# Weighted values as whole-float32 matmuls on TensorE's two column halves, and all expert weights kept split

## The chip, the cores and the metric

The kernel runs on the eight cores of one Trainium2 chip. Each core computes one element of the batch of 8, with no exchange between cores. The metric is the device time in microseconds of the slowest core, median over runs of the same program.

## The reference

Per batch element `x` is 256x128 and `ctx_1024` is 1601x128, all in float32. Two gated residual blocks:

```
x = x + tanh(g_xattn) * attention(layernorm(x), ctx)
x = x + tanh(g_ffn)   * experts(layernorm(x))

attention, 16 heads of 64:
  q = xn Wq + bq;  k = ctx Wk + bk;  v = ctx Wv + bv
  probs = softmax(q k^T / 8)           # 256 x 1601 for each head
  out = sum over heads of (probs v) Wo + bo
experts, one shared and 7 routed, hidden size 352:
  expert(x) = (silu(x Wgate) * (x Wup)) Wdown
  routed ones weighted by the two largest sigmoid scores of each row
```

The layer norms have no scale or bias. All products are wanted at about float32's accuracy.

## The kernel before

Everything of one core stays in on-chip memory. Most products are made of two-part numbers: a value `a` is kept as `hi`, its rounding to TensorE's reduced format float32r, and `lo = a - hi`, again in float32r. A product is then three float32r matmuls (hi*hi, lo*hi, hi*lo), the helper `split3` (its matmuls all bear line L1039). PSUM has eight banks of 128x512 float32: four for scores (`S`), two for transposes (`T`), one for weighted values (`PV`), one for values, queries and projected outputs (`QO`).

The context's 1601 rows are 13 tiles of 128 keys (the last has 65). Attention goes head by head, `n` from 0 to 15. For each head and each of two query tiles of 128 rows: four score chunks (512, 290, 512, 288 columns) on TensorE (L1039, `S<-ctxT,qT`), their maxima on VectorE (L754), the exponentials on ScalarE (L538), and the transposes of the probabilities on TensorE into a `T` bank (L1161, `T<-ident,probs`, four 128x128 blocks a bank, groups 0 to 5, and group 6 for the two 65-row blocks). A `T` bank is then emptied twice: ScalarE copies it as `hi` (`probs_hi`, L524 and L521), and VectorE subtracts `hi` from it for `lo` (`probs_lo`, L750 and L745), which also frees the bank.

The values `V` of four heads (a "quad", QH=4) are made by `split3` in groups of two key tiles. Those of the first quad are partly evacuated as hi by ScalarE and lo by VectorE (`first_values_hi`, `first_values_lo`); all later ones are copied by ScalarE into a staging buffer `vstage` (L500), and GpSimd makes hi and lo from there (L425, L427).

`weighted_values(n, g)` multiplies: its stationary operand for key tile `kt` is 128 keys x 128 columns, the 64 columns of `v_hi` beside the 64 of `v_lo`; the moving operand is `probsT` hi (256 queries), then `probsT` lo. Two float32r matmuls for each of the 13 key tiles, 26 a head, all adding up in one 128x256 area of `PV`, rows 0 to 63 with v_hi and 64 to 127 with v_lo (L1184):

```
for s in range(2):
    last = pe.matmul(PV[:, 0:SQ], vs[0:w, q % 2, kt, a, :, :]...,
                     probsT[0:w, n % 2, s, kt, :], start=..., stop=...)
```

ScalarE copies the 128x256 result (`copy_o`, L543), and `project(n)` (L1194) multiplies by `wo2`, in which Wo's 64 rows stand twice, so that both halves of the partitions are summed. This is a whole-float32 matmul, and the trace records each such matmul as two MATMUL records (64 records for 32 matmuls), each with a weight load of its own. `project` and the copy stay as they are.

The order of TensorE's work is written out by hand. In the pass for head `n` (n >= 1) the weighted values of head n-1 come at these places:

- group 0 (4 key tiles) after the transposes `P(n-1, 5)` and perhaps some values, followed by `project(n-2)`;
- groups 1 and 2 (8 key tiles) after the queries of head n+1 and transposes, next to each other;
- group 3 (1 key tile) directly behind them, or behind a step in between: `queries_pair` for n = 2, 4, ..., 12, `transpose_wk` at n = 1, `sum_crow` at n = 3.

The last head's four groups follow one another after the loop. `bank_order` lists the banks in that order, and the waits come from it. `queries(n)` is the one step in the loop whose matmuls use only 64 of the array's rows (`QO<-qp,wkT 64*128`), the kernel's one kind of matmul in the loop on part of the array.

The eight experts' weights (shared one first) are loaded by SyncE, from the time after `crow` on, into two raw buffers, each reload when the raw buffer is split. Experts 0 to 2 have room beside attention's tensors. Experts 3 to 7 (`w_over`) lie over attention tensors that have been used up, so GpSimd's `split_expert` for them waits on late points: experts 3 and 4 on the last values and queries, 5 and 6 on the last scores, 7 on the second layer norm; ScalarE makes the hi parts of 6 and 7 (L608, L609). The experts' matmuls (L1320, L1352) follow the second layer norm.

Of the kernel before, what the change touches and what calls it, by code (L numbers as in the profile page):

```python
# [31 lines left out]
P = 128  # L32
# [19 lines left out]
QH = 4  # L52
# [6 lines left out]
SPARE = 2  # L59
OVER = NE - 1 - SPARE  # L60
ACT_SPLITS = (NE - 2, NE - 1)
# [22 lines left out]
def bank_order():  # L84
# [30 lines left out]
    for key in qo:  # L115
        if key[0] in ("qp", "qA") or key == ("V", 0, 1):
# [4 lines left out]
    return t_at, qo_at, split_at, staged_at  # L121


T_AT, QO_AT, QO_SPLIT_AT, STAGED_AT = bank_order()
# [14 lines left out]
def build(nc, x, ctx, g_xattn, g_ffn, Wq, bq, Wk, bk, Wv, bv, Wo, bo,  # L139
# [33 lines left out]
    vstage = sb("vstage", [P, 2, BANK])  # L173
    w_spare = sb("w_spare", [P, SPARE, 2, WCOLS], F32R)

# [26 lines left out]
    w_over = sb("w_over", [P, OVER, 2, WCOLS], F32R, ffn_late)  # L202
    sb("over_pad", [P, 6 * H * DH + 2 * SKE + 6 * SQ - OVER * 2 * WCOLS], F32, ffn_late)
# [28 lines left out]
    ev_full, ev_hi, ev_free = sem("ev_full"), sem("ev_hi"), sem("ev_free")  # L232
    v_staged, v_step, v_split = sem("v_staged"), sem("v_step"), sem("v_split")
    d_full, d_hi, d_lo = sem("d_full"), sem("d_hi"), sem("d_lo")
# [5 lines left out]
    we_hi, we_lo, act_hi = sem("we_hi"), sem("we_lo"), sem("act_hi")  # L240
# [15 lines left out]
    def expert(e):  # L256
        return w_first if e == 0 else w_spare[:, e - 1] if e <= SPARE else w_over[:, e - 1 - SPARE]

# [71 lines left out]
    def _(pool):  # L330
# [53 lines left out]
        pool.wait_ge(t_hi, T_AT["bias"] + 1)  # L384
# [17 lines left out]
        def split_expert(e):  # L402
# [3 lines left out]
            if e in ACT_SPLITS:  # L406
                pool.wait_ge(act_hi, ACT_SPLITS.index(e) + 1)
            else:
                pool.wait_ge(we_loaded[k], WLOADS * (e // RAW + 1))
                pool.tensor_tensor(w[:, 0, full], w_raw[:, k, full], ones[:, 0:1].to_broadcast([P, 2 * HID + 2 * D]), ALU.mult)  # L410
                pool.tensor_tensor(w[0:n, 0, tail], w_raw[0:n, k, tail], ones[0:n, 0:D], ALU.mult).then_inc(we_hi, 1)
                pool.wait_ge(we_hi, e + 1)
# [3 lines left out]
        def split_values(q, g):  # L416
            i = STAGED_AT[("V", q, g)]
            t0, m = V_GROUPS[g]
            n = KLAST if t0 == KT - 1 else P
            part = lambda s: vs[0:n, q % 2, t0:t0 + m, :, s, :].rearrange("p t a f -> p (t a) f")  # L420
            raw = vstage[0:n, i % 2, 0:m * QH * DH].rearrange("p (t f) -> p t f", f=DH)
            pool.wait_ge(v_staged, i + 1)
            if q >= 2 and g == 0:
                pool.wait_ge(pv_done, QH * (q - 1))
            pool.tensor_tensor(part(0), raw, ones[0:n, 0:1].unsqueeze(2).to_broadcast([n, m * QH, DH]), ALU.mult).then_inc(v_step, 1)  # L425
            pool.wait_ge(v_step, i + 1)
            pool.tensor_tensor(part(1), raw, part(0).bitcast(F32), ALU.subtract).then_inc(v_split, 1)  # L427

        for q in range(H // QH):
            for g in range(0 if q else 4, len(V_GROUPS)):  # L430
                split_values(q, g)
            if q == 1:
                pool.wait_ge(wr_loaded, 32)
                pool.wait_ge(zeros, 2 + NR + 2)

                steps[0] += 1
                pool.tensor_tensor(wr_bias[:, :], wr_raw[:, :], rb[:, :], ALU.mult).then_inc(pool_step, 1)
                pool.wait_ge(pool_step, steps[0])
                two_parts(wr[:, 0, :], wr[:, 1, :], wr_bias[:, :], ones[:, 0:NE], wr_split)
                split_expert(0)  # L440
            if q == 2:
                split_expert(1)
        split_expert(2)

        pool.wait_ge(qo_full, max(QO_AT[("V", H // QH - 1, len(V_GROUPS) - 1)], QO_AT[("qp", NP - 1)]) + 1)
        split_expert(3)
        pool.wait_ge(qo_full, QO_AT[("qA", H - 1)] + 1)
        split_expert(4)

        pool.wait_ge(scores, 8 * H)  # L450
        split_expert(5)
        split_expert(6)
        inverse_deviation(2 * (QT * 2 + 1))
        pool.wait_ge(xn_ready, 2 * QT)
        split_expert(7)
# [3 lines left out]
    def _(act):  # L459
# [33 lines left out]
        def copy_v(q, g):  # L493
            t0, m = V_GROUPS[g]
            n = KLAST if t0 == KT - 1 else P
            act.wait_ge(qo_full, QO_AT[("V", q, g)] + 1)
            i = STAGED_AT[("V", q, g)]
            if i >= 2:
                act.wait_ge(v_split, i - 1)
            act.activation(vstage[0:n, i % 2, 0:m * QH * DH], QO[0:n, 0:m * QH * DH], ACT.Copy).then_inc(v_staged, 1)  # L500

        def first_values_hi(g):
            t0, m = V_GROUPS[g]
# [9 lines left out]
        def probs_hi(n, g):  # L513
            tiles = key_tiles(g)
            bank, signal = (drain_bank(g), d_hi) if drains(n, g) else (bank_of(("P", n, g)), t_hi)
            if signal is d_hi:
                act.wait_ge(d_full, list(DRAIN).index(g) + 1)
# [41 lines left out]
        for n in range(H):  # L559
# [12 lines left out]
            if n == 0:  # L572
                first_values_hi(1)
# [826 lines left out]
```

## Time and profile before

| | |
|---|---|
| median of 3 runs | 268.83 us (268.80 to 269.09) |
| profiled execution, its time | 268.7 us |
| its span, slowest core (5) | 266.9 us; other cores 262.7 to 265.3 |
| TensorE busy | 254.0 us, 95% |
| VectorE busy | 207.6 us, 78% |
| ScalarE busy | 175.0 us, 66% |
| GpSimd busy | 108.2 us, 41% |
| 128x256 weighted values, L1184 | 416 matmuls |

The time lies 1.8 us above the span. All rows are of core 5. "PE" is TensorE's matmuls and "PEld" its weight loads, DVE is VectorE, ACT ScalarE, POOL GpSimd. A matmul's busy time contains its way through the array, so neighbours overlap; what one costs in a row of them is the distance from start to start.

### The profile page before, as it was taken

Reading aid. Unit: us, or ns where it says so; the run is one execution under the profiler, and the core shown is the slowest. Engines: PE = TensorE matmul, PEld = TensorE weight load, DVE = VectorE, ACT = ScalarE, POOL = GpSimd, SP = SyncE. Lnnn points to the kernel's source line nnn. Section 1 sums busy time; section 2 is a strip of 40 time slices with the busy share of each in tenths; the row PEclk is TensorE's granted clock in tenths of the full one; section 3 lists DMA queues with packets and bytes.
Section 4 is the critical chain, followed back from the end, with each engine's and each line's share of the span. In section 5 each row is a group of like instructions: output and inputs, shape, how many; then the busy total and the mean of one; then the engine's idle time right before and its main releaser. Section 6 shows DMA issues by size and latency. Waiting matters only on the chain.

```text
span 266.9 us, 5248 instructions; the slowest of 8 cores (262.7 to 266.9 us)
## 1 busy us (share of the span) xinstructions
PE 254.0 (95%) x1835; PEld 233.6 (88%) x1835; DVE 207.6 (78%) x520; ACT 175.0 (66%) x368; POOL 108.2 (41%) x118
## 2 busy tenths in 40 slices
PE   5799999999999999999999999999998999889995
PEld 4588789999999999999999999999986888889994
DVE  2357998878887988787879887878779799539975
ACT  2225776777677667776777777777775767446763
POOL 4179871333333545151518060615194427440000
PEclk9959999999999999999999999999999999999999
DMA  4696000000140020000000200000004020200000
GB/s 92 186 240 100 2 2 4 0 0 2 25 139 0 4 81 0 2 1 2 0 2 0 82 2 0 2 0 4 0 19 145 2 81 2 81 2 0 4 1 20
DMA packets 11657, 8.91 MB, mean 33 GB/s; under 512 B 1566, under 2 KB 11120, under 8 KB 11632
## 3 DMA queue, kind: packets, MB, share of 16 engines
q1 hardware_dynamic: 11312, 8.44, 12.3%
q8 instruction: 15, 0.25, 0.3%
q10 hardware_dynamic: 320, 0.14, 0.2%
q14 instruction: 10, 0.08, 0.1%
HBM read 8.45 MB, written 0.13 MB: 32 GB/s over the span
## 4 chain that ended last, share of the span: by engine, by line
PE 81%; DVE 7%; DMA 4%; ACT 3%; issue 1%; POOL 1%; SPq 1%; DVEq 0%; POOLq 0%
PE S L1039 25%; PE PV L1184 16%; PE T L1161 16%; PE QO L1039 9%; PE S L1320 4%; DMA ctx_raw<-in_ctx 4%; PE QO L1194 2%; DVE cmax L754 2%; PE T L1320 2%; PE PV L1352 2%; ACT probs L538 1%; DVE probsT L750 1%; PE QO L1352 1%; POOL w_over L413 1%; DVE dsum L772 1%
## 5 line engine op out<-in xcount | busy, mean ns | idle before, releaser
L1039 PE MATMUL S<-ctxT,qT 128*128 128x512 f32 (+2 forms) x384 | 90.5, 365 | 0.6 <-ACT probs L538 0.6
L524 ACT ACTIVATE probsT<-T 128x512 fp32r<-128x512 f32 x94 | 56.4, 601 | 44.2 <-PE T L1161 44.1
L754 DVE TENSOR_REDUCE cmax<-S 128x1 f32<-128x512 f32 (+2 forms) x128 | 70.2, 568 | 17.3 <-PE S L1039 15.7
L1039 PEld LDWEIGHTS S<-ctxT,qT 128*128 128x128 f32 x384 | 63.1, 194 | 7.2 <-ACT probs L538 0.8
L1161 PE MATMUL T<-ident,probs 128*128 128x128 f32 (+1 forms) x406 | 63.2, 275 | 2.2 <-DVE probsT L750 1.9
L425 POOL TENSOR_TENSOR vs<-vstage,ones 128x512 fp32r<-128x512 f32 (+1 forms) x24 | 23.2, 968 | 97.0 <-ACT vstage L500 97.0
L750 DVE TENSOR_TENSOR probsT<-T,probsT 128x512 fp32r<-128x512 f32 x94 | 62.3, 679 | 0.0
L538 ACT ACTIVATE probs<-S,shift 128x802 f32<-128x802 f32 x64 | 59.0, 929 | 0.5 <-DVE shift L768 0.2
L1184 PE MATMUL PV<-probsT,vs 128*128 128x256 f32 (+1 forms) x416 | 57.0, 284 | 0.1
L1161 PEld LDWEIGHTS T<-ident,probs 128*128 128x128 f32 (+1 forms) x406 | 48.5, 140 | 9.6 <-DVE probsT L750 2.6
L1184 PEld LDWEIGHTS PV<-probsT,vs 128*128 128x128 f32 (+1 forms) x416 | 51.4, 188 | 0.6 <-issue 0.3
L427 POOL TENSOR_TENSOR vs<-vstage,vs 128x512 fp32r<-128x512 f32 (+1 forms) x24 | 28.6, 1191 | 1.9
L1039 PE MATMUL QO<-wv_s,ctxT 128*128 128x256 f32 (+1 forms) x138 | 22.2, 294 | 0.0
L1039 PEld LDWEIGHTS QO<-wv_s,ctxT 128*128 128x128 f32 (+1 forms) x138 | 17.6, 184 | 0.0
L500 ACT ACTIVATE vstage<-QO 128x512 f32<-128x512 f32 (+1 forms) x24 | 13.5, 563 | 4.0 <-PE QO L1039 2.9
L789 DVE SCALAR_TENSOR_TENSOR x<-QO,rden,x 128x128 f32<-128x128 f32 x32 | 9.7, 345 | 5.5 <-PE QO L1194 5.4
L538 ACT ACTIVATION_READ_ACCUMULATOR probs<-S,shift 128x1 f32 x64 | 13.1, 205 | 0.0
L413 POOL TENSOR_TENSOR w_over<-w_raw,w_over 128x960 fp32r<-128x960 f32 x5 | 11.2, 2245 | 3.5 <-ACT w_over L609 2.5
L1194 PE MATMUL QO<-wo,o_sb 128*128 128x128 f32 x64 | 10.1, 281 | 0.7 <-ACT o_sb L543 0.7
L410 POOL TENSOR_TENSOR w_over<-w_raw,ones 128x960 fp32r<-128x960 f32 x3 | 5.4, 1785 | 12.8 <-PE QO L1039 6.9
L694 DVE SCALAR_TENSOR_TENSOR qp<-QO,bcol,qp 128x256 fp32r<-128x256 f32 x8 | 3.9, 483 | 7.7 <-ACT qp L483 7.7
L1205 PE MATMUL S<-ident 128*128 128x128 f32 x45 | 8.1, 343 | 1.7 <-POOL ident L335 1.7
(182 smaller groups left out, 308.9 us busy)
## 6 DMA issues: line engine op xcount, KB each, us to landing
w_raw<-in_L_ffn_routed_gate SPq DMA_DIRECT2D x7, 176.0 KB, 2.3
w_raw<-in_L_ffn_routed_up SPq DMA_DIRECT2D x7, 176.0 KB, 2.4
wo<-in_L_xattn_Wo SPq DMA_DIRECT2D x2, 512.0 KB, 11.9
w_raw<-in_L_ffn_routed_down SPq DMA_DIRECT2D x14, 64.0 KB, 2.2
ctx_raw<-in_ctx SPq DMA_DIRECT2D x3, 256.0 KB, 8.7
wq_raw<-in_L_xattn_Wq SPq DMA_DIRECT2D x1, 448.0 KB, 10.0
probs<-in_L_xattn_bk SPq DMA_DIRECT2D x1, 448.0 KB, 10.8
wk_raw<-in_L_xattn_Wk SPq DMA_DIRECT2D x1, 448.0 KB, 8.3
```

What stands on the lines that cost most here:

```text
L413: pool.tensor_tensor(w[:, 1, full], w_raw[:, k, full], w[:, 0, full].bitcast(F32), ALU.subtract)
L425: pool.tensor_tensor(part(0), raw, ones[0:n, 0:1].unsqueeze(2).to_broadcast([n, m * QH, DH]), ALU.mult).then_inc(v_step, 1)
L427: pool.tensor_tensor(part(1), raw, part(0).bitcast(F32), ALU.subtract).then_inc(v_split, 1)
L524: act.activation(probsT[:, n % 2, 0, kt:kt + 4, qt * P:(qt + 1) * P], bank.rearrange("p (m q) -> p m q", m=4), ACT.Copy).then_inc(signal, 1)
L538: act.activation(probs[:, u % 3, at:at + w], S[:, 2 * part:2 * part + 2, :].rearrange("p c n -> p (c n)")[:, 0:w], ACT.Exp, bias=shift[:, ...
L750: dve.tensor_tensor(part(1), bank.rearrange("p (m q) -> p m q", m=4), part(0).bitcast(F32), ALU.subtract).then_inc(signal, 1)
L754: dve.tensor_reduce(cmax[:, qt, c:c + 1], S[:, c, 0:CHUNKS[c][2]], AX.X, ALU.max).then_inc(chunk_max, 1)
L1039: last = pe.matmul(o, stationary(s), moving(m), start=start and i == 0, stop=stop and i == 2)
L1161: last = pe.transpose(bank[0:w, i * P:(i + 1) * P], probs[:, (2 * n + qt) % 3, kt * P:kt * P + w], ident[:, :])
L1184: last = pe.matmul(PV[:, 0:SQ], vs[0:w, q % 2, kt, a, :, :].rearrange("p s f -> p (s f)"), probsT[0:w, n % 2, s, kt, :], start=(kt == 0 an ...
L1194: last = pe.matmul(QO[:, t * D:(t + 1) * D], o_sb[:, n % 2, t * P:(t + 1) * P], wo2[:, n, :], start=True, stop=True)
L1320: last = pe.matmul(o[0:n, :], expert(e)[:, s, part * HID + at:part * HID + at + n], xnT[:, m, :], start=(i == 0), stop=(i == 2))
```

## The change

The weighted values are no longer made of two-part numbers. `vs` and `probsT` hold one float32 each, and each key tile is one whole-float32 matmul with 64 stationary columns. Key tiles with an even number write rows 0 to 63 of `PV`, those with an odd number rows 64 to 127, that is, the two column halves of the array take turns. The order of TensorE's steps is as before.

A `T` bank is emptied once, by VectorE (`copy_probs`); `probs_hi` and `probs_lo` go. The values are copied from PSUM by ScalarE straight into `vs` (`copy_v`); `vstage`, `first_values_hi`, `first_values_lo` and GpSimd's `split_values` go. The memory that comes free takes the two parts of experts 1 to 7 (`w_spare`), expert 0 stays in `w_first`. GpSimd splits all eight one after another, each when it is loaded and with no other wait; ScalarE's part in that goes, and GpSimd's step of the second layer norm stands behind all eight.

```
-    w_spare = sb("w_spare", [P, SPARE, 2, WCOLS], F32R)
+    w_spare = sb("w_spare", [P, NR, 2, WCOLS], F32R)
-    vs = sb("vs", [P, 2, KT, QH, 2, DH], F32R, attn_only)
+    vs = sb("vs", [P, 2, KT, QH, DH], F32, attn_only)
-    probsT = sb("probsT", [P, 2, 2, KT, SQ], F32R, attn_only)
+    probsT = sb("probsT", [P, 2, KT, SQ], F32, attn_only)
...
# gpsimd
-            if e in ACT_SPLITS:
-                pool.wait_ge(act_hi, ACT_SPLITS.index(e) + 1)
...
+        for e in range(NE):
+            split_expert(e)
         inverse_deviation(2 * (QT * 2 + 1))
-            pool.wait_ge(xn_ready, 2 * QT)
-        split_expert(7)
# scalar: copy_v
+            bank, signal = (PV, ev_free) if q == 0 and g in PV_VALUES else (QO, v_copied)
...
+            act.activation(vs[0:n, q % 2, t0:t0 + m, :, :].rearrange("p t a f -> p (t a f)"), bank[0:n, 0:m * QH * DH],
+                           ACT.Copy).then_inc(signal, 1)
# vector: in the places of probs_lo
+        def copy_probs(n, g):
...
+                dve.wait_ge(t_full, T_AT[("P", n, g)] + 1)
+            if g == 0 and n >= 2:
+                dve.wait_ge(pv_done, n - 1)
...
+                dve.tensor_copy(probsT[:, n % 2, kt:kt + 4, qt * P:(qt + 1) * P],
+                                bank.rearrange("p (m q) -> p m q", m=4)).then_inc(signal, 1)
# tensor: weighted_values
-                for s in range(2):
-                    last = pe.matmul(PV[:, 0:SQ], vs[0:w, q % 2, kt, a, :, :].rearrange("p s f -> p (s f)"),
-                                     probsT[0:w, n % 2, s, kt, :], start=(kt == 0 and s == 0), stop=(kt == KT - 1 and s == 1))
+                side = kt % 2
+                last = pe.matmul(PV[side * DH:(side + 1) * DH, 0:SQ], vs[0:w, q % 2, kt, a, :], probsT[0:w, n % 2, kt, :],
+                                 start=(kt < 2), stop=(kt >= KT - 2))
```

## Rows read from the trace of the kernel before

**Rows 1.** Page: head and busy line.
```profile
span 266.9 us, 5248 instructions; the slowest of 8 cores (262.7 to 266.9 us)
...
PE 254.0 (95%) x1835; PEld 233.6 (88%) x1835; DVE 207.6 (78%) x520; ACT 175.0 (66%) x368; POOL 108.2 (41%) x118
```

**Rows 2.** TensorE's waits, whole span: waiter <- releaser: us, times, longest.
```profile
PE T L1161 <- DVE probsT L750: 1.9, 2, 1.3
...
PE S L1039 <- ACT probs L538: 0.6, 1, 0.6
...
PE PV L1039 <- DVE vs L714: 0.4, 1, 0.4
PE T L1161 <- ACT probs L538: 0.3, 1, 0.3
```

**Rows 3.** Stretches: us, busy and count per engine, granted clock, DMA.
```profile
16.40:17.90 1.50, 1.50 (x9) 1.50 (x8) 0.91 (x2) 0.00 (x0) 1.42 (x2) 0.50 1.04 207
54.00:197.00 143.00, 143.00 (x1049) 131.99 (x1049) 115.98 (x285) 102.66 (x213) 56.99 (x54) 1.00 0.06 16
```

**Rows 4.** Chain of waits within one head: start us, us, what.
```profile
120.94 2.11 PE PV L1184 x18
123.06 0.70 PE S L1039 x3
123.75 0.44 PE T L1161 x4
...
127.34 0.94 PE PV L1184 x8
128.27 0.49 PE QO L1194 x4
```

**Rows 5.** TensorE's timeline, later in that head: start us, us, what.
```profile
132.15 0.60 PE L1161 MATMUL T<-ident,probs 128*128 128x128 f32 x4
132.68 0.62 PE L1039 MATMUL QO<-qp,wkT 64*128 64x256 f32 x3
133.23 0.66 PE L1161 MATMUL T<-ident,probs 128*128 128x128 f32 x4
133.64 2.12 PE L1184 MATMUL PV<-probsT,vs 128*128 128x256 f32 x16
135.59 0.52 PE L1039 MATMUL QO<-xnT,wq_s 128*128 128x256 f32 x3
```

**Rows 6.** TensorE's timeline at granted clock 0.5.
```profile
16.66 0.57 PE L1105 MATMUL PV<-cprod,ones 128*128 128x2 f32 x2
17.09 0.35 PE L1103 MATMUL PV<-G_s,xnT 128*128 128x4 f32 x1
```

**Rows 7.** Page, costliest groups: busy us, mean ns, idle before.
```profile
L524 ACT ACTIVATE probsT<-T 128x512 fp32r<-128x512 f32 x94 | 56.4, 601 | 44.2 <-PE T L1161 44.1
...
L425 POOL TENSOR_TENSOR vs<-vstage,ones 128x512 fp32r<-128x512 f32 (+1 forms) x24 | 23.2, 968 | 97.0 <-ACT vstage L500 97.0
L750 DVE TENSOR_TENSOR probsT<-T,probsT 128x512 fp32r<-128x512 f32 x94 | 62.3, 679 | 0.0
...
L1184 PE MATMUL PV<-probsT,vs 128*128 128x256 f32 (+1 forms) x416 | 57.0, 284 | 0.1
...
L427 POOL TENSOR_TENSOR vs<-vstage,vs 128x512 fp32r<-128x512 f32 (+1 forms) x24 | 28.6, 1191 | 1.9
...
L413 POOL TENSOR_TENSOR w_over<-w_raw,w_over 128x960 fp32r<-128x960 f32 x5 | 11.2, 2245 | 3.5 <-ACT w_over L609 2.5
...
L410 POOL TENSOR_TENSOR w_over<-w_raw,ones 128x960 fp32r<-128x960 f32 x3 | 5.4, 1785 | 12.8 <-PE QO L1039 6.9
```

**Rows 8.** Chain of waits between attention and the experts.
```profile
231.40 1.75 issue
...
233.18 0.71 POOL rstd L358
```

More of the change, by code:

```diff
@@ L120, in bank_order @@
             staged_at[key] = len(staged_at)
-    return t_at, qo_at, split_at, staged_at
-T_AT, QO_AT, QO_SPLIT_AT, STAGED_AT = bank_order()
+    t_split_at = {key: i for i, key in enumerate(key for key in t if key[0] != "P")}
+    return t_at, t_split_at, qo_at, split_at, staged_at
+T_AT, T_SPLIT_AT, QO_AT, QO_SPLIT_AT, STAGED_AT = bank_order()
 def freed(key):
@@ L256, in expert @@
     def expert(e):
-        return w_first if e == 0 else w_spare[:, e - 1] if e <= SPARE else w_over[:, e - 1 - SPARE]
+        return w_spare[:, e - 1] if e else w_first
     def ffn_banks(k):
@@ L405, in split_expert @@
             n = HT[2][1]
-            if e in ACT_SPLITS:
-                pool.wait_ge(act_hi, ACT_SPLITS.index(e) + 1)
[L408 to L412, printed above, removed]
+            pool.wait_ge(we_loaded[k], WLOADS * (e // RAW + 1))
@@ L413, in split_expert @@
+            pool.tensor_tensor(w[:, 0, full], w_raw[:, k, full], ones[:, 0:1].to_broadcast([P, 2 * HID + 2 * D]), ALU.mult)
+            pool.tensor_tensor(w[0:n, 0, tail], w_raw[0:n, k, tail], ones[0:n, 0:D], ALU.mult).then_inc(we_hi, 1)
+            pool.wait_ge(we_hi, e + 1)
             pool.tensor_tensor(w[:, 1, full], w_raw[:, k, full], w[:, 0, full].bitcast(F32), ALU.subtract)
             pool.tensor_tensor(w[0:n, 1, tail], w_raw[0:n, k, tail], w[0:n, 0, tail].bitcast(F32), ALU.subtract).then_inc(we_lo, 1)
[L416 to L452, printed above, removed]
+        pool.wait_ge(wr_loaded, 32)
+        pool.wait_ge(zeros, 2 + NR + 2)
+        steps[0] += 1
+        pool.tensor_tensor(wr_bias[:, :], wr_raw[:, :], rb[:, :], ALU.mult).then_inc(pool_step, 1)
@@ L453, in _ @@
+        pool.wait_ge(pool_step, steps[0])
+        two_parts(wr[:, 0, :], wr[:, 1, :], wr_bias[:, :], ones[:, 0:NE], wr_split)
+        for e in range(NE):
+            split_expert(e)
         inverse_deviation(2 * (QT * 2 + 1))
-        pool.wait_ge(xn_ready, 2 * QT)
-        split_expert(7)
     @block.scalar
@@ L565, in _ @@
             if n == 0:
-                first_values_hi(0)
+                copy_v(0, 0)
             else:
-                probs_hi(n - 1, 5)
                 for ticket in v_tickets(n - 1)[1]:
@@ L572, in _ @@
             if n == 0:
-                first_values_hi(1)
+                copy_v(0, 1)
             exponential(n, 0, 1)
@@ L576, in _ @@
                 wkT_hi(1)
-                first_values_hi(2)
+                copy_v(0, 2)
                 act.wait_ge(g_loaded, 32)
@@ L828, in _ @@
             if n >= 1:
-                probs_lo(n - 1, 3)
+                copy_probs(n - 1, 3)
             if n == 2:
@@ L850, in _ @@
             if n >= 1:
-                probs_lo(n - 1, 2)
+                copy_probs(n - 1, 2)
             chunk_maximum(n, 1, 1)
@@ L855, in _ @@
             else:
-                probs_lo(n - 1, 6)
+                copy_probs(n - 1, 6)
             chunk_maximum(n, 1, 2)
@@ L877, in _ @@
         den_sum(n)
-        probs_lo(n, 3)
+        copy_probs(n, 3)
         den_reciprocal(n)
-        probs_lo(n, 4)
+        copy_probs(n, 4)
         den_gate(n)
         for g in DRAIN:
-            probs_lo(n, g)
+            copy_probs(n, g)
         accumulate(n - 1)
@@ L1053, in qo_for @@
             if staged:
-                pe.wait_ge(v_staged, staged)
+                pe.wait_ge(v_copied, staged)
         def transpose_wk(i):
@@ L1169, in weighted_values @@
             if drains(n, last):
-                pe.wait_ge(d_lo, list(DRAIN).index(last) + 1)
+                pe.wait_ge(d_copied, list(DRAIN).index(last) + 1)
             else:
```

123 lines of the change are left out of this document (26 added, 97 removed).

## The prediction

> **What bounds the kernel now.** I read the page's busy line first: TensorE is busy 254.0 of 266.9 us and VectorE, the next, 207.6 (table above) [rows 1]. A busy matmul row can hide gaps, so the stretches came second: from 54 to 197 us TensorE is busy 143.00 of 143.00 us, at granted clock 1.00, ScalarE 102.66, VectorE 115.98 and GpSimd 56.99 [rows 3]. Third, TensorE's waits: the ones that this change can touch are 1.9 us on VectorE's `probsT`, 0.6 and 0.3 on the exponentials and 0.4 on `vs` [rows 2]. Fourth, the chain of waits inside one head: it stays on TensorE through scores, transposes, values, weighted values and projection [rows 4]. So inside attention the time is the sum of TensorE's steps. Relief for ScalarE, VectorE or GpSimd is worth 3.2 us at the most, the sum of those four waits; what TensorE's own steps cost counts in full.
>
> **Weighted values before.** A run of 18 takes 2.11 us, one of 8 takes 0.94 [rows 4], one of 16 takes 1.95 from its start to the next [rows 5]: 0.1175 us a matmul of 256 columns by the first two. 416 of them [rows 7] make 48.9 us.
>
> **Weighted values after: records.** 16 heads x 13 tiles are 208 whole-float32 matmuls, and each leaves two records, as the projection's do (4 records for 2 matmuls, 0.49 us by the chain, 0.11 us each from start to start) [rows 4]. So again 416 records, now of 64 stationary and 256 moving columns. No such record is in the trace. From below: a record can't stream 256 columns faster than the float32r ones do, 0.1175. From above: the projection's record of 128 columns costs 0.11, and twice the columns 0.22. The 0.11 could be the weight load and not the stream: transposes, with 128 columns and the same load, cost 0.11 as well [rows 4], and at half the clock, where all doubles, records that move only 2 columns stand 0.21 apart, which is the load's pace ((17.09 - 16.66)/2) [rows 3, 6]. I take 0.22, from the projection, the nearest row of the same kind of arithmetic; it is also what a 512-column float32r record takes (0.70/3 = 0.23) [rows 4], as if each moving column went through twice. The Trainium skill ("FP8 and Floating Point Precision", TensorE Precision Notes) counts four passes through the array for true float32; over two records that would be two passes in each, and the sum the same 0.22; no row here shows the passes.
>
> **Side by side or one after the other.** Nothing in the trace runs on column halves. If all 416 records queue up: 416 x 0.22 = 91.5 us. If the halves overlap, the order of issue still counts: tile A's two records use the same half and follow one another, B's first can start with A's second, B's second with the next A's first. So m tiles in a row take m + 1 record times, not m: the first and the last record are alone. I take the overlap. What the rows have for it: a full-width float32r record already feeds 128 columns with one new 4-byte value per row and clock (256 in 0.1175 us); two half-width float32 records at half the pace ask for the same number of values and no more of the array.
>
> **The borders.** Weighted values come in separate runs. In each pass n = 1 to 15 group 0 is one and groups 1 to 3 a second, which another step cuts in two at n = 1, 2, 3, 4, 6, 8, 10 and 12; the last head is one run: 30 + 8 + 1 = 39 runs. Record times: 208 + 39 = 247, x 0.22 = 54.3 us.
> Going to a part of the array and back costs extra, and here the trace has a near row: the queries, on 64 of 128 rows. From the transposes at 132.15 to the queries_pair at 135.59 are 3.44 us [rows 5] for 8 transposes x 0.109 (0.44/4 [rows 4]), 3 query matmuls and 16 weighted values x 0.1175: 3.10 us. The rest, 0.34, is the price of one excursion: the queries start at 132.68 while the first transpose after them starts 0.55 later, not 3 x 0.1175 = 0.35. Part of it is a weight load that can't go ahead under a running matmul; with 64 columns I take half of 0.11 off: 0.29. From below it could be 0 (column halves may need no emptying of the array), from above 0.34. 39 x 0.29 = 11.3 us. The rule of the Trainium skill ("TensorEngine Tiling (Array Packing)", Key Properties) speaks against this change in the same way: changing the tiling mode drains TensorE. By it the 39 excursions are paid, by its next item (tiles operate independently) the overlap is had; the trace agrees with the first by its 0.34 us, and shows nothing on the second.
>
> **Sum on TensorE.** 54.3 + 11.3 - 48.9 = +16.7 us.
>
> **The other engines.** ScalarE loses 94 copies of 601 ns with their 44 us of idle time, GpSimd its 24 pairs of 968 and 1191 ns [rows 7]; ScalarE's 24 value copies remain, now into `vs`, and the 4 first groups as well. VectorE's 94 subtractions of 679 ns [rows 7] become copies: no row shows a plain copy out of PSUM; between ScalarE's 601 for the same bank and 679, I take 640, 3.7 us less over the span, none of it on the path. The bank cycle of `T` loses ScalarE's 601 ns. New waits: `copy_probs` of group 0 waits for the weighted values of head n-2, done a head earlier; VectorE holds the maxima behind it, but the wait is over before. `copy_v` waits likewise. GpSimd's eight splits, each (1785 + 2245 ns and two tails; [rows 7]) about 5 us, make 40 us from some 75 us on; SyncE's reloads, one per split, move with them into the stretch that has TensorE full and so nothing to delay. Of the 3.2 us of waits I give back 2; the bounds are 0 and 3.2.
>
> **Between attention and experts** nothing is to be had. The chain has 1.75 us there after GpSimd's last w_over split, and then 0.71 for the inverse deviation [rows 8]; the latter starts when VectorE's statistics are in, which wait for the last projection, so early splits gain 0. GpSimd's work of the experts phase was under it too. If GpSimd's splits were not done by then (40 us of work within 150), the norm would wait; they are.
>
> **Total.** +16.7 - 2 = +14.7 on the profiled execution's own 268.7 us gives 283.4; that time is 0.1 below the median of 268.83, so 283.5, say 283. A difference within 0.2% (0.5 us) is no change that a measurement of this kernel can tell.
>
> **Rivals.**
> 1. *Cheap border*: halves overlap, an excursion costs nothing beyond the lone records. +54.3 - 48.9 - 2 = +3.4: 272. For it: both modes use all 128 rows, unlike the queries. Against: the 0.34 us. Chance 0.18.
> 2. *No overlap*: 91.5 + 11.3 - 48.9 - 2 = +52: 321. For it: no row shows overlap, and two records of one float32 matmul may hold the array for each other. Against: the argument on values per clock. Chance 0.11. With a third of the overlap lost, 54.3 + 37.2/3 = 66.7 in the place of 54.3, it is 296: chance 0.09.
> 3. *The other side, borders that hide themselves*: the lone first and last record of a run overlap with the neighbours' full-width matmuls and nothing is emptied, so a record costs only its stream. 208 x 0.22 = 45.8, against 48.9 before: -3.1, and -2 of waits: 263.6. It decides from the price of a run: 5.1/39 = 0.13 us, lone record and border together, is where the kernel breaks even. Against it: one lone record alone is 0.22. Chance 0.06.
> 4. *A record at one column a clock*: 0.1175, so 247 x 0.1175 = 29.0, + 11.3 - 48.9 - 2 = -10.6: 258. For it: nothing shows that the projection's 0.11 is stream and not load. Chance 0.03.
> That the change doesn't do what it says would show as GpSimd still working at the end; its waits leave no way to that.
>
> **How the numbers follow.** The likeliest, 283, has 0.53; its own range is 277 to 289 (0.2 to 0.34 us an excursion, a record at 0.215 to 0.235, 0 to 3.2 us back). With rivals 1 and 2: the range 269.5 to 302 leaves out rival 2 in full (0.11) and rivals 3 and 4 (0.09), 0.20 together. Faster by over 0.2%: rivals 3 and 4, less 0.01 near the border: 0.08. Within 0.2%: that 0.01 and 0.02 of rival 1: 0.03. Slower: 0.89.
>
> **What would show it.** In the changed kernel's trace L1184's successor must have 416 records of 64 stationary columns; starts about 0.11 us apart on average in the middle of a run mean overlap, 0.22 none, and 0.06 rival 4. The gap between the last transpose and the next full-width matmul around a run tells the border. TensorE should stay at 143 of 143 us in the middle, with heads longer by (16.7 - 2)/16 = 0.9 us; ScalarE should fall by about 56 us and VectorE's copies lie at 600 to 680 ns; the experts phase should take what it did. The forecast is wrong if a head gets no longer, or if the granted clock leaves 1.00 in attention.

## The result, and the profile after

The changed kernel takes 278.69 us (median of 4 runs, 278.07 to 279.53) against 268.96 for the kernel before, timed beside it: 9.7 us more, a ratio of 1.036 (95% interval 1.0327 to 1.0392). The forecast was 283, +14.7: slower as said, by two thirds of the size. All comparisons here leave out disturbed executions.

The page of the changed kernel, slowest core: span, busy lines, then groups (busy us, mean ns | idle before, releaser).

```profile
span 276.3 us, 5056 instructions; the slowest of 8 cores (269.5 to 276.3 us)
...
PE 265.1 (96%) x1835; PEld 214.1 (78%) x1835; DVE 204.4 (74%) x516; ACT 114.6 (41%) x252; POOL 60.7 (22%) x74
...
L657 DVE COPY probsT<-T 128x512 f32<-128x512 f32 x94 | 62.3, 679 | 0.0
L1084 PE MATMUL PV<-probsT,vs 128*64 128x256 f32 (+1 forms) x416 | 56.9, 388 | 0.0
```

Against [rows 1, 7]: the two ScalarE and VectorE passes over a `T` bank are one, ScalarE's busy time fell from 175.0 to 114.6 us and GpSimd's from 108.2 to 60.7, and TensorE's grew from 254.0 to 265.1. VectorE's plain copy takes 679 ns, just what the subtraction took [rows 7], so my 640 gained nothing. The middle of attention (us, busy and count of each engine, clock, DMA):

```profile
54.00:197.00 143.00, 141.94 (x981) 110.31 (x980) 110.63 (x264) 58.07 (x127) 38.54 (x32) 1.00 0.11 32
```

TensorE is busy 141.94 of 143.00 us, against 143.00 [rows 3], at clock 1.00: still the bound, with 981 matmuls there where there were 1049. GpSimd's splits on this core lie ahead of 118 us; behind them TensorE's row shows no gap:

```profile
118.00:225.00 107.00, 107.00 (x743) 83.82 (x742) 82.66 (x205) 43.52 (x95) 0.00 (x0) 1.00 0.00 1
```

The same places as [rows 4, 5], now (TensorE's timeline: start us, us, what):

```profile
124.78 0.60 PE L1062 MATMUL T<-ident,probs 128*128 128x128 f32 x4
125.31 0.61 PE L940 MATMUL QO<-qp,wkT 64*128 64x256 f32 x3
125.86 0.66 PE L1062 MATMUL T<-ident,probs 128*128 128x128 f32 x4
126.44 2.37 PE L1084 MATMUL PV<-probsT,vs 128*64 128x256 f32 x18
128.75 0.96 PE L940 MATMUL S<-ctxT,qT 128*128 128x512 f32 x3
...
132.31 0.95 PE L940 MATMUL QO<-wv_s,ctxT 128*128 128x256 f32 x6
133.19 1.08 PE L1084 MATMUL PV<-probsT,vs 128*64 128x256 f32 x8
134.21 0.71 PE L1094 MATMUL QO<-wo,o_sb 128*128 128x128 f32 x4
```

A run of 8 records takes 1.02 us from start to next start (0.94 before), one of 18 takes 2.31 (2.19 before). What the merged lines hide are the starts of the single records. These are the starts (us) of the records of the 18-record run, read from the same trace:

```
126.442 126.449 | 126.709 126.715 | 126.924 126.931 | 127.140 127.147
127.356 127.363 | 127.572 127.579 | 127.788 127.794 | 128.004 128.010
128.219           128.439     (then scores)
```

Two records begin 7 ns apart, and the next two 216 ns later (267 after the first pair): the halves do run together, and there is no lone record at either end of a paired stretch. Only the thirteenth tile, which has no partner, leaves its two records 220 ns apart.

Between attention and the experts, and in the experts, nothing changed: from the last projection to the end are 36.1 us where there were 36.0 (core 5).

### The profile page after: what moved, and what is told of

Its sections match the earlier page's. It is cut to its first block, busy times and chain, and to the rows that moved or that the text cites. A ratio compares the mean times of both kernels' runs of the same rounds, so it can differ in the third digit from the quotient of the medians.

```text
span 276.3 us, 5056 instructions; the slowest of 8 cores (269.5 to 276.3 us)
## 1 busy us (share of the span) xinstructions
PE 265.1 (96%) x1835; PEld 214.1 (78%) x1835; DVE 204.4 (74%) x516; ACT 114.6 (41%) x252; POOL 60.7 (22%) x74
## 4 chain that ended last, share of the span: by engine, by line
issue 47%; PE 29%; POOL 14%; DMA 4%; SPq 2%; ACT 2%; DVE 1%; POOLq 0%; DVEq 0%
PE S L940 7%; POOL w_spare L404 6%; POOL w_spare L401 4%; PE S L1220 4%; PE PV L1084 4%; DMA ctx_raw<-in_ctx 3%; PE T L1062 3%; PE QO L940 3%; PE T L1220 2%; PE PV L1252 2%; PE QO L1252 1%; POOL w_spare L402 1%; POOL w_spare L405 1%; POOL w_first L404 1%; DMA w_raw<-in_L_ffn_shared_down 1%
## 5 line engine op out<-in xcount | busy, mean ns | idle before, releaser
L940 PE MATMUL S<-ctxT,qT 128*128 128x512 f32 (+2 forms) x384 | 91.9, 369 | 0.1
L657 DVE COPY probsT<-T 128x512 f32<-128x512 f32 x94 | 62.3, 679 | 0.0
L1084 PE MATMUL PV<-probsT,vs 128*64 128x256 f32 (+1 forms) x416 | 56.9, 388 | 0.0
L1084 PEld LDWEIGHTS PV<-probsT,vs 128*64 128x64 f32 (+1 forms) x416 | 28.5, 136 | 16.5 <-issue 3.6
L463 ACT ACTIVATE vs<-QO 128x512 f32<-128x512 f32 (+1 forms) x25 | 14.1, 564 | 65.2 <-PE QO L940 65.2
L451 ACT ACTIVATE qT<-QO 128x256 fp32r<-128x256 f32 x15 | 5.8, 384 | 29.3 <-PE QO L940 29.3
L404 POOL TENSOR_TENSOR w_spare<-w_raw,w_spare 128x960 fp32r<-128x960 f32 x7 | 15.7, 2237 | 0.5
L1094 PEld LDWEIGHTS QO<-wo,o_sb 128*128 128x128 f32 x64 | 8.3, 190 | 6.5 <-issue 6.5
L401 POOL TENSOR_TENSOR w_spare<-w_raw,ones 128x960 fp32r<-128x960 f32 x7 | 12.5, 1784 | 0.0
L401 POOL TENSOR_TENSOR w_first<-w_raw,ones 128x960 fp32r<-128x960 f32 x1 | 1.8, 1786 | 42.2 <-DMA w_raw<-in_L_ffn_shared_down 42.2
```

The source lines that it names most:

```text
L404: pool.tensor_tensor(w[:, 1, full], w_raw[:, k, full], w[:, 0, full].bitcast(F32), ALU.subtract)
L463: act.activation(vs[0:n, q % 2, t0:t0 + m, :, :].rearrange("p t a f -> p (t a f)"), bank[0:n, 0:m * QH * DH], ACT.Copy).then_inc(signal, 1)
L657: dve.tensor_copy(probsT[:, n % 2, kt:kt + 4, qt * P:(qt + 1) * P], bank.rearrange("p (m q) -> p m q", m=4)).then_inc(signal, 1)
L940: last = pe.matmul(o, stationary(s), moving(m), start=start and i == 0, stop=stop and i == 2)
L1084: last = pe.matmul(PV[side * DH:(side + 1) * DH, 0:SQ], vs[0:w, q % 2, kt, a, :], probsT[0:w, n % 2, kt, :], start=(kt < 2), stop=(kt >= K ...
L1094: last = pe.matmul(QO[:, t * D:(t + 1) * D], o_sb[:, n % 2, t * P:(t + 1) * P], wo2[:, n, :], start=True, stop=True)
```

## The experiments

In each, the kernel before was timed anew, and the ratio is to that; where it moved, a difference between two changed kernels is read from their ratios. For all of them a useful measure is the length of a pass: from its first score record to the next pass's. In passes 8 to 13 the cores agree within about 0.1 us, so a hundredth can be read where the whole time scatters by a few tenths. Core 5, us:

```
pass                        8      9     10     11     12     13     14
kernel before            13.30  11.89  13.29  12.94  13.28  11.91  13.32
changed                  14.22  12.46  14.26  13.56  14.21  12.46  12.12
serial                   15.98  14.24  15.99  15.29  15.98  14.28  13.89
full_width               15.84  14.35  15.81  15.45  15.85  14.37  14.05
group3                   13.98  12.57  14.02  13.59  13.97  12.53  12.12
group3_exp_first         13.98  12.36  14.02  13.40  13.97  12.36  12.12
one_run                  14.64  12.96  14.60  14.27  14.64  12.97  12.87
one_run_project_later    15.42  13.78  15.47  15.09  15.43  13.81  13.69
last_tile_halved         14.02  12.26  14.05  13.36  14.00  12.26  11.92
queries_full_rows        13.86  12.46  13.89  13.49  13.92  12.43  11.75
all_together             13.42  12.88  13.44  13.95  13.45  12.89  11.55
all_exp_first            13.42  12.87  13.44  13.91  13.45  12.94  11.55
sum_by_reduce_before     13.30  11.89  13.29  12.94  13.28  11.91  11.98
```

Passes 8, 10 and 12 have three runs of weighted values and grew by 0.92 to 0.97 us; 9, 11 and 13 have two and grew by 0.55 to 0.62. GpSimd does nothing in these passes of the changed kernel and TensorE has no gap (the row 118.00:225.00 above), so this growth is neither the moved splits nor a wait long enough to show: it is in TensorE's own steps.

**1. Do the halves overlap?** The tiles of one half first, then those of the other:

```
-                side = kt % 2
+                side = int(kt >= 7)
...
-                                 start=(kt < 2), stop=(kt >= KT - 2))
+                                 start=kt in (0, 7), stop=kt in (6, KT - 1))
```

> The changed kernel (278.7 us), with the 13 key tiles of a head on one column half first (tiles 0 to 6) and on the other then (7 to 12), in place of taking turns. Same matmuls, same result. Theory, halves overlap: in the changed kernel's trace records come in pairs 7 ns apart and 216 ns from pair to pair, so a head costs 14 steps of 0.216 us; here it must cost 26, that is 16 x 12 x 0.216 = 41.5 us more: 320 us. Rival, the pairs are only how the records are written and the halves never ran together: no change, 279.

Measured: 306.06 us, ratio 1.135 (1.126 to 1.145) to the kernel before. The rival "they never ran together" falls, by 27 us. But it is not 320 either. A pass grew by 1.76 us, 8 steps of 0.216 and not 12, and the 18-record run shows why:

```profile
123.02 1.94 PE L1084 MATMUL PV<-probsT,vs 128*64 128x256 f32 x8
124.89 0.71 PE L1094 MATMUL QO<-wo,o_sb 128*128 128x128 f32 x4
...
130.69 3.29 PE L1084 MATMUL PV<-probsT,vs 128*64 128x256 f32 x18
133.92 0.96 PE L940 MATMUL S<-ctxT,qT 128*128 128x512 f32 x3
```

The 8-record run (tiles 0 to 3, one half) takes 1.87 us, 8 steps and a part of the border. The run of 18 (6 records for one half, then 12 for the other) lasts 3.23 us up to the scores at 133.92: 14 steps and a part of the border, not 18. Its starts (us), from the same trace:

```
130.693 | 130.959 | 131.175 131.181 | 131.391 131.448 | 131.607 131.664
131.823 131.880 | 132.096 | 132.312 | 132.528 | 132.743 | 132.959 | 133.175
133.391 | 133.611           (then scores)
```

The twelve records of the second half need twelve starts at least one step apart, the last of them 133.611, and only the series 131.181, 131.448, 131.664, 131.880, 132.096 and on has them. So the second half began when the first had started three of its six records, and four records of each ran side by side. If records could only start in the order of the program, the first record of the second half could start no earlier than the first half's sixth, and 17 steps would be the least. 8 more steps in 16 heads are 16 x 8 x 0.216 = 27.6 us, 306.3 with the changed kernel's time. So TensorE starts matmuls for a free half ahead of earlier ones that wait for their own half. That is also what pairs the records in the changed kernel: tile B's first record goes with tile A's first, not with its second. The Trainium skill ("TensorE: Matmul & The Clock Gate", Part 3, The mechanism) has matmuls in program order in start and end. This trace differs in the starts, by three records at 131.181, and the measurement decides; of the ends it shows nothing, as the profile's ends of matmuls are modelled.

**2. Whose is the border?** Whole-float32 over the full array, a neighbouring head's 64 columns beside the head's own:

```
+                two = min(a, QH - 2)
+                last = pe.matmul(PV[:, 0:SQ], vs[0:w, q % 2, kt, two:two + 2, :].rearrange("p a f -> p (a f)"),
+                                 probsT[0:w, n % 2, kt, :], start=(kt == 0), stop=(kt == KT - 1))
```

> The changed kernel, with the weighted values as whole-float32 matmuls over the full array: 128 stationary columns, the head's own 64 and those of a neighbouring head (so half of the partitions of PV hold another head's product and the output is not the reference's). Nothing runs on a column half. Theory, the border belongs to the change of the array's mode: as many steps in a row as in the one-half-then-the-other kernel (416 x 0.22), but the 39 borders of some 0.33 us are gone: 13 us below that kernel, 307. Rival, the border belongs to float32 matmuls among float32r ones: as slow as that kernel, 320.

Measured: 1.134 (1.124 to 1.145) times the kernel before's 269.98, 306 us by that ratio. The distance to the kernel of experiment 1 is nil, and the expectation's "13 below" is missed because that kernel had four steps fewer a head than I thought. The passes give the answer: 15.84 and 14.35 against 13.30 and 11.89 before are 2.54 and 2.46 us more, and 26 records at 0.216 in place of 0.1205 (0.94 and 2.19 us from start to next start for its 8 and 18) are 2.48. Less than 0.1 us a pass is left over for two or three borders, with float32 among float32r matmuls everywhere. And its run of 8, start to next start, is pure steps (core 3):

```profile
126.17 1.89 PE L1084 MATMUL PV<-probsT,vs 128*128 128x256 f32 x8
127.90 0.61 PE L1094 MATMUL QO<-wo,o_sb 128*128 128x128 f32 x4
128.34 0.60 PE L1062 MATMUL T<-ident,probs 128*128 128x128 f32 x4
```

8 x 0.216 = 1.73. It also settles the price of a record: 0.216 for 256 columns, with 128 stationary columns here as with 64 in the changed kernel, and twice what a transpose with the same 128-column load takes. So the stream and not the weight load sets it, as I had taken from the projection.

**3. Fewer borders.** Group 3 always directly behind group 2 (8 runs fewer):

> The changed kernel, with group 3 of the weighted values directly behind group 2 always, ahead of queries_pair, transpose_wk and sum_crow: 31 runs in place of 39. Theory, each run costs a border (steady passes of three runs grew by 0.94 us, those of two by 0.58: 0.36 for the third): 8 x 0.36 = 2.9 us less, 275.8. Rival, the loss of the change is not at the borders but in GpSimd's splits or in float32 itself: 278.7.

Measured: 277.44 us, ratio 1.030 (1.021 to 1.039), against 1.036 (1.033 to 1.039) for the changed kernel: by the whole time, not told apart. By the passes: the even ones lost 0.24 us, the odd ones grew by 0.03 to 0.11. TensorE's timeline at the beginning of pass 9, core 7:

```profile
140.54 0.62 PE L940 MATMUL QO<-xnT,wq_s 128*128 128x256 f32 x3
141.00 0.87 PE L940 MATMUL S<-ctxT,qT 128*128 128x512 f32 x3
141.71 0.60 PE L1062 MATMUL T<-ident,probs 128*128 128x128 f32 x4
142.06 1.55 PE L940 MATMUL S<-ctxT,qT 128*128 128x290 f32 x6
143.44 0.60 PE L1062 MATMUL T<-ident,probs 128*128 128x128 f32 x4
```

The two score chunks at 142.06 take 1.38 us to the next start; at the same place of the changed kernel they take 1.21. ScalarE in the same stretch:

```profile
138.04 0.92 ACT L477 ACTIVATE probs<-S,shift 128x802 f32<-128x802 f32 x1
138.85 0.20 ACT L477 ACTIVATION_READ_ACCUMULATOR probs<-S,shift 128x1 f32 x1
141.20 0.47 ACT L443 ACTIVATE qp<-QO,bcol 128x256 fp32r<-128x256 f32 x1 [2.15 <-PE QO L940]
141.57 0.92 ACT L477 ACTIVATE probs<-S,shift 128x799 f32<-128x799 f32 x1
```

The second exponential (799 columns), which frees the score bank, belongs to the same row maximum as the one at 138.04, and ScalarE was free from 139.05. It starts at 141.57 only, behind `qp_hi` (141.20), which sat 2.15 us waiting for TensorE's `queries_pair`. I had moved that step back by moving group 3 forward.

**4. The same with that queue mended**: `exponential(n, 1, 1)` ahead of `qp_hi` in ScalarE's order.

```
-            if n % 2 == 0 and n // 2 + 1 < NP:
-                qp_hi(n // 2 + 1)
             exponential(n, 1, 1)
+            if n % 2 == 0 and n // 2 + 1 < NP:
+                qp_hi(n // 2 + 1)
```

> The kernel with group 3 behind group 2 (278.5 us), and in ScalarE's order the last exponential of the pass, exponential(n, 1, 1), ahead of qp_hi in place of behind it. In that kernel moving the group took 0.33 us out of every even pass at the border, but the score chunks (0,1) and (0,2) of the next pass then took 1.38 in place of 1.21 us. Theory: they wait for that exponential, which stands in ScalarE's queue behind qp_hi, and qp_hi waits for queries_pair, which now comes 0.4 us later on TensorE; ahead of it the wait goes and the saving of the 8 borders is whole: 8 x 0.34 = 2.7 us off the changed kernel's 278.7, 276. Rival: the exponential is late by VectorE's maxima: no change against 278.5.

Measured: 277.79 us, ratio 1.030 (1.023 to 1.036). In the whole time too small to see; in the passes exact: 14.22 + 12.46 became 13.98 + 12.36, 0.34 us, the full price of one border. (TensorE's timeline, core 7.)

```profile
140.81 1.36 PE L940 MATMUL S<-ctxT,qT 128*128 128x290 f32 x6
142.01 0.60 PE L1062 MATMUL T<-ident,probs 128*128 128x128 f32 x4
```

The two chunks are back at 1.20 us. Since they take 1.21 in the changed kernel, the exchange by itself had nothing to give there, and the 0.34 is the border's. The cause of experiment 3's loss is shown: it was the queue.

**5. All groups in one run** (16 runs in place of 39):

```
-                weighted_values(n - 1, 0)       # behind the values
...
-                weighted_values(n - 1, 1)
-                weighted_values(n - 1, 2)
+                for g in range(4):
+                    weighted_values(n - 1, g)
```

> The changed kernel, with all four groups of a head's weighted values in one run, where groups 1 and 2 were: 16 runs in place of 39. Theory, 23 borders of 0.33 us fewer: 7.6 us less, 271.1, at best; where group 0 also covered a wait (for a T bank or a score bank), some of it comes back as that wait, 271 to 275. Rival, losses elsewhere: 278.7, or more by the lost cover.

Measured: 286.15 us, ratio 1.061 (1.051 to 1.071): slower than the changed kernel, not faster. The 271 to 275 missed; the rival's "more by the lost cover" came. TensorE there, with ScalarE's copy of the values between (core 7):

```profile
133.72 0.95 PE L940 MATMUL QO<-wv_s,ctxT 128*128 128x256 f32 x6
134.71 0.60 ACT L463 ACTIVATE vs<-QO 128x512 f32<-128x512 f32 x1 [4.05 <-PE QO L940]
...
135.41 0.68 PE L1094 MATMUL QO<-wo,o_sb 128*128 128x128 f32 x4 [0.73 <-issue]
```

`project` needs the `QO` bank in which the values still stand, until ScalarE has copied them (134.71 to 135.31); the profile books the wait as "issue", but `project` starts 0.10 us behind that copy. Group 0 of the weighted values, 0.94 us of work, had covered it. From the values' start to the next step are now 1.69 us in the place of 0.88. The borders saved were the smaller part.

**6. Another cover for it**: `project(n - 2)` behind the next score chunk.

> The kernel with one run of weighted values a head (287.5 us, slower by 8.8 than the changed kernel), with project(n - 2) moved behind the first score chunk of the second query tile (and group 0 in its old place at n = 1 only). In that kernel the values before project took 1.68 and 1.11 us to the next step, in the place of 0.88 and 0.52: project waits there for ScalarE's copy of the QO bank, which group 0 had covered. Theory: with another cover the 0.6 to 0.8 us in 12 passes go and the 22 borders saved remain, 22 x 0.33 = 7.3 less what comes back as waits for exponentials: 272 to 276. Rival: one run has a cost of its own, as the exponentials of the pass are late: 283 or more.

Measured: its executions lie between 297 and 326 us, too far apart for a ratio, and the passes have to tell: those of the profiled execution on core 5, whose clock is 1.00 there, are 0.8 to 0.9 us longer than experiment 5's. The rival holds in sign. TensorE waited for VectorE's `probsT` 20 times, 12.1 us in total (core 2), where the changed kernel has 2 such waits with 2.1 us on that core:

```profile
PE T L1062 <- DVE probsT L657: 12.1, 20, 1.2
PE S L940 <- ACT probs L477: 4.2, 10, 0.6
```

So group 0, whose 0.94 us stood between transposes that share two banks, seems to have covered the `T` banks as well; that is read from the waits and was not tested alone. Which of the two moves costs how much was not separated.

**7. The thirteenth tile on both halves**, 128 queries each:

```
+                if kt == KT - 1:
+                    for side in range(2):
+                        cols = slice(side * P, (side + 1) * P)
+                        last = pe.matmul(PV[side * DH:(side + 1) * DH, cols], vs[0:w, q % 2, kt, a, :], probsT[0:w, n % 2, kt, cols], ...)
```

> The changed kernel, with the thirteenth key tile of a head (65 keys) computed as queries 0 to 127 on one column half and 128 to 255 on the other. Theory: an odd tile leaves one half idle for two records of 0.218 us; halved, its four records of 128 columns go in pairs and take 2 x 0.11: 16 x 0.22 = 3.5 us less, 275.2. Rival: weight loads or a fixed cost of a record set the pace there, or TensorE then waits for the exponentials: under 1 us gained.

Measured: 276.00 us, ratio 1.025 (1.021 to 1.030): 3.0 us below the changed kernel by the ratios. Every pass lost 0.20 us, for 0.22 expected. The odd tile was worth what it said.

**8. Queries on all rows**, the same border from the other dimension:

```
-            split3(bank[:, 0:SQ], lambda s: wkT[rows, s, p, :], lambda m: qp[rows, m, :], ...)
+            split3(bank[:, 0:SQ], lambda s: wkT[:, s, p, :], lambda m: qz[:, a, m, :], ...)
...
+            for a in range(2):                     # ScalarE, and likewise VectorE
+                rows = slice(a * DH, (a + 1) * DH)
+                last = act.activation(qz[rows, a, 0, :], QO[rows, 0:SQ], ACT.Identity, bias=bcol[rows, p:p + 1])
```

> The changed kernel with the queries' matmuls on all 128 rows: qp is kept once for each head of a pair in a tensor qz whose other 64 rows are zero, and the stationary operand is the whole pair's wkT. Two 64-row copies in ScalarE and in VectorE take the place of one of 128 rows. Theory: any change of the array's mode costs about 0.34 us a border, whichever dimension is cut (the forecast priced the column halves from this very row); full-width float32 matmuls among others paid none. So 15 to 16 excursions x 0.34 = 5 us less: 273.6. Rival: the queries' 0.34 was a wait (for their bank or for wkT), not the array: no change, or some 1 us more for the added copies.

Measured: 276.88 us, ratio 1.029 (1.024 to 1.034): 1.8 us less, not 5, and the intervals still touch. TensorE's timeline, core 7:

```profile
134.15 0.60 PE L1071 MATMUL T<-ident,probs 128*128 128x128 f32 x4
134.50 0.61 PE L950 MATMUL QO<-qz,wkT 128*128 128x256 f32 x3
134.95 0.60 PE L1071 MATMUL T<-ident,probs 128*128 128x128 f32 x4
135.48 1.95 PE L1093 MATMUL PV<-probsT,vs 128*64 128x256 f32 x16
```

From the transposes at 134.15 to the weighted values are 1.33 us; in the changed kernel the same stretch (124.78 to 126.44 above) is 1.66. So 0.33 us went where I said, once in every pass, and the mode's price doesn't depend on which dimension is cut. But passes 8 and 9 together became only 0.36 shorter, not 0.67. The rest went at the beginning of pass 9 (core 5): VectorE's `qz` copies, 0.98 us in the place of 0.48, stand ahead of the pass's first maximum, which comes 1.53 us into the pass in the place of 0.99, and the `T` bank's copy behind it makes the score chunk ahead of the next transposes last 0.71 in the place of 0.48.

**9 and 10. All edits together** (7, 8, group 3 behind group 2, and the edit of experiment 11), without and with the exponential ahead:

> The changed kernel with four edits: the queries on all rows (-5.1 expected), the thirteenth tile halved (measured -3.0), group 3 behind group 2 (about -1 by its steady passes), dsum by reduction (about -1). If the terms add up: 278.7 - 10 = 268.6, level with the kernel before. Rival: TensorE gets so short that exponentials and T banks (VectorE) become the waits, as where group 0 was moved: 271 or more.

> The kernel with the four edits (274.9 us), and the same exchange in ScalarE's order. There the two score chunks take 1.99 us in the place of 1.2 in 7 odd passes. Theory: the terms add up once that wait is gone, 7 x 0.78 = 5.4 us less: 269.5, level with the kernel before. Rival: the wait for the exponentials is by VectorE's maxima or the T bank's copies and stays: 273 or more.

Measured: 274.87 us (1.019, 1.012 to 1.025) and 275.12 (1.022, 1.015 to 1.030); both rivals came. The terms don't add up and the exchange of experiment 4 gained nothing: even passes lost 0.8 us, odd ones are 0.4 longer than in the changed kernel. In the second kernel the wait for the exponential is gone and another stands in its place, here at the beginning of pass 9 on core 7 (ScalarE and VectorE, then TensorE):

```profile
137.98 0.95 ACT L449 ACTIVATE qz<-QO,bcol 64x256 fp32r<-64x256 f32 x2 [0.77 <-PE QO L950]
...
138.97 0.98 DVE L619 SCALAR_TENSOR_TENSOR qz<-QO,bcol,qz 64x256 fp32r<-64x256 f32 x2 [2.04 <-ACT qz L449]
...
139.98 0.69 DVE L672 TENSOR_REDUCE cmax<-S 128x1 f32<-128x512 f32 x1
...
141.14 0.68 DVE L667 COPY probsT<-T 128x512 f32<-128x512 f32 x1
```

```profile
140.38 0.64 PE L950 MATMUL S<-ctxT,qT 128*128 128x288 f32 x3
141.88 0.55 PE L1071 MATMUL T<-ident,probs 128*128 128x128 f32 x3 [0.86 <-DVE probsT L667]
```

The copies of `qz`, each two instructions of 64 rows (0.95 and 0.98 us), stand in VectorE's queue ahead of the pass's first maximum. VectorE sat 2.04 us waiting for ScalarE's half, the first maximum came at 139.98, the `T` bank's copy at 141.14, and TensorE's transposes waited 0.86 us for the bank. Half-height copies cost what whole ones do (0.47 us for a whole one in experiment 3's rows), and it was these that took back half of experiment 8's gain.

**11 and 12. GpSimd's splits and one small addition of VectorE.** Passes 4 to 7 of the changed kernel are longer than their steady length on most cores, by up to 2.3 us together, and differently on each; it is the time in which GpSimd splits the eight experts. VectorE and GpSimd on core 2:

```profile
98.73 2.14 DVE L680 TENSOR_TENSOR dsum<-den 128x2 f32<-128x2 f32 x1
99.07 1.78 POOL L401 TENSOR_TENSOR w_spare<-w_raw,ones 128x960 fp32r<-128x960 f32 x1
...
100.79 0.45 DVE L662 TENSOR_REDUCE cmax<-S 128x1 f32<-128x290 f32 x1
100.81 0.45 POOL L402 TENSOR_TENSOR w_spare<-w_raw,ones 96x128 fp32r<-96x128 f32 x1
101.16 0.68 DVE L657 COPY probsT<-T 128x512 f32<-128x512 f32 x1
...
101.89 0.66 PE L1062 MATMUL T<-ident,probs 128*128 128x128 f32 x4 [1.43 <-DVE probsT L657]
```

`dsum` adds two 128x2 halves of `den` and takes 0.15 us as a rule. Here it takes 2.14 and ends with GpSimd's operation; the copy of the `T` bank stands behind it, and TensorE waits 1.43 us. The Trainium skill ("SBUF — State Buffer", SBUF: two separate sides) tells of an exclusive lock on the port pair that VectorE and GpSimd share, which a VectorE operation with two SBUF inputs needs while GpSimd reads SBUF. The trace agrees, 2.14 us for a sum of four numbers a row. And the kernel before has the same thing: the timeline there at pass 14, which is 1.2 us longer than in the changed kernel:

```profile
200.40 0.69 DVE L754 TENSOR_REDUCE cmax<-S 128x1 f32<-128x512 f32 x1 [1.14 <-PE S L1039]
...
200.81 2.25 POOL L413 TENSOR_TENSOR w_over<-w_raw,w_over 128x960 fp32r<-128x960 f32 x1
...
201.01 2.08 DVE L772 TENSOR_TENSOR dsum<-den 128x2 f32<-128x2 f32 x1
203.01 0.45 DVE L754 TENSOR_REDUCE cmax<-S 128x1 f32<-128x290 f32 x1
...
204.11 0.66 PE L1161 MATMUL T<-ident,probs 128*128 128x128 f32 x4 [1.31 <-DVE probsT L750]
```

The edit, alone in either kernel, gives the operation one input operand in place of two:

```
-dve.tensor_tensor(dsum[:, n % 2, :], den[:, n % 2, :, 0], den[:, n % 2, :, 1], ALU.add)
+dve.tensor_reduce(dsum[:, n % 2, :], den[:, n % 2, :, :], AX.X, ALU.add)
```

> The changed kernel with dsum (VectorE's sum of the two halves of the softmax denominator) as a reduction over one tensor in place of an addition of two. Theory: a VectorE operation with two SBUF tensors waits for GpSimd's running split (dsum took 2.14 us on core 2, from 98.73 to 100.87, with GpSimd's 1.78 us split ending at 100.8; the median of dsum is 0.15), and the T bank's copy behind it made TensorE wait 1.4 us. With one tensor it stays near 0.16 us in all passes, passes 4 to 7 go to their steady 12.5 to 14.3 us, and the slowest core loses 1 to 2 us: 277. Rival, GpSimd holds back any VectorE operation then, or the waits come from rden (it also shows up to 1.6 us): the wait moves to the next operation, no change, 278.7.

Measured: 278.12 us, ratio 1.031 (1.027 to 1.036); the profiled cores' passes 4 to 7 are at their steady lengths on two cores and within 0.3 us of them on three; on the other three 1.2 to 1.65 us over the four passes remain, where `rden` (up to 1.85 us, 0.22 as a rule; core 5) is now the one held. By the ratios the gain is 1.2 us of 1.7 expected, but the intervals still touch; the passes show it.

> The kernel before with the same edit of dsum alone. There dsum takes 2.08 us once on every core, in pass 14, which lasts 13.3 us in the place of 12.1 in the changed kernel, with a wait of TensorE of 1.3 us. Theory: pass 14 gets 1.2 us shorter, so 0.4 to 0.5% faster than before: 267.7. Rival: same time as before, pass 14 stays at 13.3.

```profile
L772 DVE TENSOR_REDUCE dsum<-den x16: 143/146/151, 33.0 to 225.3; 128x2 f32<-128x4 f32 x16
```

Measured: 267.89 us, ratio 0.9945 (0.9928 to 0.9962). `dsum` stays between 0.143 and 0.151 us (duration min/median/max in ns, core 7), pass 14 went from 13.32 to 11.98. This version is faster than both kernels.

## Why the forecast was right in sign and a half too large

**The bound**: right. TensorE's own steps set the time before and after, what came back from the other engines is some 2 us net, and the whole loss is in TensorE's queue.

**Records, 0.22 each**: right; 0.216 (224 of them 0.9 us less than I had), and shown by the full-width kernel to be the stream's pace.

**The step that failed: m + 1 record times a run.** I let tile B's first record start with tile A's second, by the order of issue, and counted 39 lone steps, 247 in all. TensorE reorders between halves, B's first goes with A's first, and only the odd thirteenth tile is alone: 208 + 16 = 224 steps. That is 23 x 0.22 = 5.1 us too much, and it is as large as the whole miss; the other errors nearly cancel.

**The border, 0.29**: too low. What is directly measured is a removed border: 0.34 (experiment 4) and 0.33 (experiment 8). The half of 0.11 that I took off for the narrower weight load was not there. 39 x 0.34 = 13.3, 2.0 more than I had.

**The old price** was 0.1205 in its runs (0.94 and 2.19 us a head from start to next start) and not 0.1175: 50.1 us, 1.2 more to be set against.

**The sum on TensorE again**: 224 x 0.216 + 13.3 - 50.1 = +11.6 where I had +16.7.

**The 2 us of waits given back**: right in size, and that was luck. The largest wait behind it, 1.3 of the 1.9 us on `probsT` [rows 2], is the one at 204.11 above: the collision of `dsum` with a split, which no lighter `T` bank cycle would have ended. It went because the splits moved away. And 2 us is what is left of larger terms, here on core 5: 1.1 us less ahead of pass 1 (a part that differs between cores by 4 to 5 us in either kernel), 1.2 less in pass 14 where its borders should have added 0.6, 0.15 more from pass 15 on where 0.8 was due; against it about 1.5 of new collisions in passes 4 to 7, up to 2.3 on another core. A part of what passes 14 and 15 gave back is the `T` bank: TensorE's transposes ahead of group 0 there take 0.53 us, in the place of 0.81 in pass 14 (in the kernel before with `dsum` already mended) and 0.79 in pass 15. 11.6 less some 2 is +9.6, measured +9.7; which core is the slowest decides the last microsecond, so the closeness says little.

**VectorE's copy, 640**: 679, no gain by itself. **GpSimd's splits in attention**: I had them as costing nothing, since nobody waits for GpSimd. They do cost: through a port, not through a semaphore. **Between attention and experts**: right, 36.1 against 36.0 us from the last projection on.

**Rivals**: 1 (cheap border) and 3 (borders that hide) fall by the 0.34 us. 2 (no overlap) falls by the pairs of records and by experiment 1. 4 (one column a clock) falls by 0.216.

Open: what sets TensorE's reach in taking a matmul ahead (in experiment 1 the first one passed three earlier records, in one arrangement only), and how experiment 6's loss divides between its two moves.

## What to carry to other kernels

Two half-width float32 matmuls side by side are as fast as one full-width pass, no faster; so a change to them is paid by its borders: count how often the array changes between whole and part, 0.34 us each time here, and put such matmuls into few, even-numbered runs. Before a step is moved on the bounding engine, ask what it covers (here a bank's copy and a `T` bank) and which queue has something urgent standing behind the wait for it: four moves here (experiments 3, 5, 6 and 8) lost all or half of their gain there. And look for small VectorE operations with two SBUF inputs while GpSimd works: one line's change made the kernel before 0.55% faster.

## What the runs showed of the hardware

- Column halves with whole float32 run together: pairs of records 7 ns apart, 216 ns a pair, as much as one full-width record of 256 columns.
- TensorE starts matmuls out of program order when they go to a free half: ahead of three earlier records in experiment 1.
- Leaving the full array and coming back costs 0.33 to 0.34 us for 64 columns as for 64 rows; changes from float32r to float32 over the full array cost less than 0.1 us a pass, for all of its runs together.
- A VectorE addition of 128x2 with two SBUF inputs takes 0.15 us alone and up to 2.14 while GpSimd runs a 960-column operation; as a one-input reduction at most 0.16.
- A copy of 64 rows costs what one of 128 does (two take 0.95 us on ScalarE, one of 128 rows 0.47).
